# A feed-forward half woven into an attention loop, with silu by tanh

**Profile.** The page is one execution under the profiler, slowest core; times in us unless marked ns, Lnnn a source line. Parts: engine busy times, 40 slices in busy tenths (PEclk is TensorE's granted clock), DMA queues, the critical chain, the costliest instruction groups (busy, mean ns, idle before and its releaser), DMA issues.

```text
span 165.4 us, 5267 instructions
## 1 busy us (share of the span) xinstructions
PE 153.3 (93%) x2206; PEld 107.3 (65%) x2215; DVE 122.9 (74%) x354; ACT 79.1 (48%) x135; POOL 42.1 (25%) x62
## 2 busy tenths in 40 slices
PE   7978999999999999996798779999999999999993
PEld 5636768778788686675485555466784774565673
DVE  6589465899999888999679878759667583745562
ACT  1346698477443367984387735448203412302110
POOL 7833809900030003894510120330003000000000
PEclk9999999999999999999999999999999999999999
DMA  4989000000000000000000000000000000100001
GB/s 128 399 294 400 11 4 6 4 6 4 4 4 4 4 4 4 4 4 0 0 0 0 4 0 0 2 0 0 4 0 0 0 0 4 65 0 0 0 0 63
DMA packets 1895, 5.92 MB, mean 36 GB/s; under 512 B 208, under 2 KB 592, under 8 KB 1744
## 3 DMA queue, kind: packets, MB, share of 16 engines
q1 hardware_dynamic: 1152, 4.01, 6.6%
q10 hardware_dynamic: 720, 1.57, 2.6%
HBM read 5.06 MB, written 0.52 MB: 34 GB/s over the span
## 4 chain that ended last, share of the span: by engine, by line
PE 69%; DVE 17%; ACT 4%; issue 3%; POOL 2%; DMA 2%; another core or an unknown queue 0%; DVEq 0%; ACTq 0%
PE banks L1482 11%; PE banks L1504 11%; PE banks L1477 11%; PE banks L1360 7%; PE banks L1289 5%; PE banks L1258 4%; PE banks L1306 2%; DMA x_all<-in_x 2%; PE banks L1339 2%; DVE ffn_work L874 2%; DVE f_ah L877 2%; POOL rstd L303 2%; PE banks L1494 2%; PE banks L1325 2%; PE banks L1296 1%
## 5 line engine op out<-in xcount | busy, mean ns | idle before, releaser
L584 ACT ACTIVATE vz<-banks 128x512 f32<-128x512 f32 x20 | 11.8, 595 | 25.5 <-PE banks L1477 17.9
L1504 PEld LDWEIGHTS banks<-ews,vz 128*128 128x128 f32 x160 | 19.7, 192 | 4.5 <-issue 3.9
L991 DVE TENSOR_TENSOR vz<-vz,banks 128x512 f32<-128x512 f32 x20 | 13.7, 685 | 11.4 <-PE banks L1494 3.3
L1482 PE MATMUL banks<-nT,ews 128*128 128x512 f32 x40 | 20.5, 597 | 0.2
L1477 PE MATMUL banks<-nT,ews 128*128 128x512 f32 x40 | 20.2, 595 | 0.1
L1504 PE MATMUL banks<-ews,vz 128*128 128x128 f32 x160 | 20.1, 275 | 0.0
L1171 PE MATMUL banks<-idle 128*128 128x256 bf16 x131 | 18.8, 293 | 1.3 <-DVE idle L994 1.2
L982 DVE TENSOR_TENSOR vz<-vz,banks 128x512 f32<-128x512 f32 x20 | 13.5, 681 | 7.3 <-PE banks L1482 5.8
L1171 PEld LDWEIGHTS banks<-idle 128*128 128x128 bf16 x131 | 13.5, 105 | 5.3 <-DVE idle L994 1.2
L512 ACT ACTIVATE pT<-banks 128x768 f32<-128x768 f32 x16 | 12.6, 810 | 7.4 <-PE banks L1339 6.9
L300 POOL TENSOR_SCALAR ve<-mv 128x4 f32<-128x4 f32 x8 | 2.0, 248 | 54.6 <-DVE mv L737 54.5
(11 more groups left out here) (178 smaller groups left out, 314.5 us busy)
## 6 DMA issues: line engine op xcount, KB each, us to landing
ews<-in_ew SPq DMA_DIRECT2D x1, 1928.5 KB, 8.5
fws<-in_fw SPq DMA_DIRECT2D x1, 768.0 KB, 8.0
cT<-in_ctxT ACTq DMA_DIRECT2D x2, 256.0 KB, 5.5
x_all<-in_x SPq DMA_DIRECT2D x2, 256.0 KB, 4.7
lws<-in_lw ACTq DMA_DIRECT2D x1, 449.0 KB, 8.5
sels<-in_sel ACTq DMA_DIRECT2D x1, 320.0 KB, 8.8
a<-in_aw ACTq DMA_DIRECT2D x1, 256.0 KB, 5.1
out_x<-x_all SPq DMA_DIRECT2D x1, 256.0 KB, 2.0
```

The lines of the kernel that those rows point to most:

```text
L584: nc.scalar.activation(e_sil[:, k % 2, :], bank[hidden_bank(2 * k)][:, :], ACT.Silu)\
L991: V.tensor_tensor(e_h[:, u, :], e_t[:, u, :], spread_bank(spread_of(k))[:, :], ALU.mult).then_inc(sm["e_hr"], 1)
L1482: mm(bank[hidden_bank(2 * k + 1)][:, :], expert(k % NC)[1], nT4[:, k // NC, :], start=True, stop=True).then_inc(sm["e_up"], 1)
L1504: last = mm(bank[t][:, b * D:(b + 1) * D], e_h[:, u, b * S:(b + 1) * S], expert(c)[2], start=(c == 0 and (b == 0 or s == 1 and b == 2)), s ...
```

**Timings so far.**

| | before |
|---|---|
| time, median of 3 runs | 167.12 us (167.03 to 167.23) |
| the profiled execution: time, span | 167.12 us, 165.4 us |
| TensorE matmul, busy | 153.3 us, 93% |
| VectorE, busy | 122.9 us, 74% |
| ScalarE, busy | 79.1 us, 48% |
| granted TensorE clock | 1.0 |

**Computes.**

```python
x = x + tanh(g_xattn[0]) * L0_xattn(layernorm(x), ctx, ctx)   # causal, softmax
x = x + tanh(g_ffn[0])   * L0_ffn(layernorm(x))
x = x + tanh(g_xattn[1]) * L1_xattn(layernorm(x), ctx)        # head h sees keys h, h+16, ...
x = x + tanh(g_ffn[1])   * L1_ffn(layernorm(x))               # 16 experts, top 2, and a shared one

def L0_ffn(x):        # 128 -> 512 -> 128, weights rounded to -1, 0, 1 (times a scale)
    gate = silu(bitlinear(x, w_gate))     # bitlinear rounds each token's activations
    up = bitlinear(x, w_up)               # to 8 bits by its largest magnitude
    return bitlinear(gate * up, w_down)
```

**Patch.** Half 0's feed-forward calls move from behind the attention loop into it, between sequences 4 and 7, and so do the layer-1 projections, now ahead of them. Gate and up products become two calls (`ffn_gate`, `ffn_up`), with one bank each (4 and 5) for all sequences; half 0's transposed hidden values and down products use the same two banks. For half 0 silu is computed as (tanh(g/2) + 1) * g, with a factor of one half in the scale of the up product; the product with g is a new VectorE call, `gate_product`. All sequences now use the same banks for scores and for transposed scores (SPLIT is gone). VectorE's `ffn` is cut into `ffn_product` and `ffn_scale`. The lists of all engines are in a new order. Filler behind the loop is 81 matmuls, where 89 stood.

```diff
@@ banks and waits
         def group_max(n, p):
-            held = gmax[:, p, :] if n >= SPLIT else bank[2 * p][:, JW:JW + 2 * HG]
+            held = bank[2 * p][:, JW:JW + 2 * HG]
         def score_pair(n, p):
-            return 2 if n >= SPLIT else p
+            return p
         def down_bank(n):
-            return bank[7 if n >= HALF else 6 + n % 2]
+            return bank[7 if n >= HALF else 5]
         def gate_bank(n):
-            return bank[4 if n >= HALF else 1 + n % 2]
+            return bank[4]
         def up_bank(n):
-            return bank[5 if n >= HALF else 3 + n % 2]
+            return bank[5]
         def hT_bank(n):
-            return bank[7 if n >= HALF else 5]
+            return bank[7 if n >= HALF else 4]
...
             def score_masks(n, p):
-                if n == SPLIT and p == 0:
-                    pe.wait_ge(sm["proj_out"], J_V[1] + 1)
-                    pe.wait_ge(sm["w_mean"], 1)
-                elif n >= SPLIT:
-                    pe.wait_ge(sm["a_mx"], 4 * n + 2 * p)
-                elif n:
+                if n:
                     pe.wait_ge(sm["a_exp"], 2 * (n - 1) + p + 1)
...
             def transposed_masks(n, p):
-                if n >= SPLIT:
-                    pe.wait_ge(sm["a_exp"], 2 * (n - 1) + p + 1)
-                else:
-                    pe.wait_ge(sm["a_mid"], 2 * n + p + 1)
+                pe.wait_ge(sm["a_mid"], 2 * n + p + 1)
@@ silu by tanh in half 0 (ScalarE, VectorE)
-                nc.scalar.activation(f_sil[:, u, :], gate_bank(n)[:, :], ACT.Silu,
+                nc.scalar.activation(f_sil[:, u, :], gate_bank(n)[:, :], ACT.Silu if n >= HALF else ACT.Tanh,
                                      scale=f_deq[:, 0, bass.ds(n, 1)]).then_inc(sm["f_silr"], 1)
...
+            def gate_product(n):
+
+                dve.wait_ge(sm["f_silr"], n + 1)
+                V.scalar_tensor_tensor(f_sil[:, n % 2, :], f_sil[:, n % 2, :], 1.0, gate_bank(n)[:, :],
+                                       ALU.add, ALU.mult).then_inc(sm["f_gr"], 1)
@@ waits of the two products (TensorE)
+            def ffn_gate(n):
+
+                if n % HALF == 0:
+                    pe.wait_ge(sm["w_q"], 3)
+                    pe.wait_ge(sm["f_xqTs"], n // HALF + 1)
+                if 0 < n <= HALF:
                     pe.wait_ge(sm["f_hTs"], n)
-                if n >= HALF:
+                elif n:
                     pe.wait_ge(sm["f_silr"], n)
...
+            def ffn_up(n):
+
+                if n == 0:
+                    pe.wait_ge(sm["proj_out"], J_VO[1] + 1)
+                elif n <= HALF:
+                    pe.wait_ge(sm["f_res"], n)
+                else:
                     pe.wait_ge(sm["f_hr"], n)
@@ VectorE's list after the loop (new order)
             heads_out(B - 1)
+            ffn_residual(3)
+            ffn_stats(3)
+            aggregate(2, 0)
             residual(B - 2)
...
             layer1_normalize(2, n3, 0, 'n3r')
-            ffn(4, False)
             softmax3_args(0)
-            ffn(5, False)
+            x_quantize(1)
             softmax3_normalize(0)
-            ffn(6, False)
```

More of the change, by code:

```diff
@@ L236, in maxima_apart @@
         def maxima_apart(n, p):
-            return 2 * n + p < 2 * SPLIT - 1
+            return True
         def maxima(n, p):
@@ L610, in _ @@
             max_copy(0, 1)
+            exp(0, 1)
             k_copy(1)
+            half1_masked(0)
+            max_copy(1, 0)
+            xT_copy(1)
             weights_abs(0)
-            exp(0, 1)
-            max_copy(1, 0)
             weights_abs(1)
-            xT_copy(1)
-            half1_masked(0)
             exp(1, 0)
             weights_abs(2)
+            max_copy(1, 1)
             q_copy(1)
-            max_copy(1, 1)
             half1_masked(1)
             exp(1, 1)
-            half1_masked(2)
-            half1_masked(3)
             v_copy(1)
             max_copy(2, 0)
-            max_copy(2, 1)
             weights_scaled(0)
             exp(2, 0)
+            half1_masked(2)
+            max_copy(2, 1)
             exp(2, 1)
             weights_scaled(1)
+            weights_scaled(2)
             max_copy(3, 0)
             max_copy(3, 1)
-            weights_out(0)
+            layer1_copy(0)
+            half1_masked(3)
             exp(3, 0)
             exp(3, 1)
-            max_copy(4, 0)
-            weights_scaled(2)
-            weights_out(1)
+            weights_out(0)
+            layer1_copy(1)
+            weights_out(1)
+            kq_copy(0)
+            vo_copy(0)
+            kq_copy(1)
+            max_copy(4, 0)
+            max_copy(4, 1)
+            exp(4, 0)
+            exp(4, 1)
+            vo_copy(1)
+            xqT_copy(0)
             weights_out(2)
-            exp(4, 0)
-            max_copy(4, 1)
-            exp(4, 1)
             max_copy(5, 0)
+            act.wait_ge(sm['f_deqr'], 2)
+            silu(0)
+            max_copy(5, 1)
             exp(5, 0)
-            max_copy(5, 1)
             exp(5, 1)
+            hidden_scale(0)
+            hT_copy(0)
+            silu(1)
+            hidden_scale(1)
             max_copy(6, 0)
             max_copy(6, 1)
+            hT_copy(1)
             exp(6, 0)
+            silu(2)
             exp(6, 1)
+            hidden_scale(2)
+            hT_copy(2)
+            silu(3)
             max_copy(7, 0)
@@ L1040, in _ @@
             layer_stats(1, 1 // HALF)
+            weights_clipped(1)
+            weights_clipped(2)
+            residual(2)
+            layer_stats(2, 2 // HALF)
+            heads_out(3)
+            top(4, 0)
+            residual(3)
+            layer_stats(3, 0)
+            aggregate(1, 0)
+            top(4, 1)
+            split_max(4, 0)
+            split_max(4, 1)
+            x_normalize(0)
+            x_quantize(0)
+            top(5, 0)
             top(5, 1)
+            split_max(5, 0)
@@ L1042, in _ @@
             split_max(5, 1)
-            layer_stats(2, 2 // HALF)
-            layer_stats(3, 3 // HALF)
-            aggregate(1, 0)
+            heads_out(4)
+            dve.wait_ge(sm['w_deq'], 1)
+            gate_product(0)
+            ffn_product(0)
+            ffn_scale(0)
             top(6, 0)
-            heads_out(4)
+            top(6, 1)
             split_max(6, 0)
-            top(6, 1)
+            ffn_residual(0)
+            split_max(6, 1)
+            gate_product(1)
+            ffn_product(1)
@@ L1050, in _ @@
+            ffn_scale(1)
             dve.wait_ge(sm['x_bo'], 2)
             residual(4)
-            split_max(6, 1)
-            x_normalize(0)
+            layer_stats(4, 4 // HALF)
+            heads_out(5)
+            residual(5)
+            ffn_residual(1)
+            ffn_stats(0)
+            gate_product(2)
+            ffn_product(2)
+            ffn_scale(2)
             top(7, 0)
-            heads_out(5)
             split_max(7, 0)
@@ L1058, in _ @@
             split_max(7, 1)
[L1059 to L1062, removed]
+            ffn_residual(2)
+            ffn_stats(1)
+            ffn_stats(2)
+            gate_product(3)
+            ffn_product(3)
+            layer_stats(5, 1)
+            ffn_scale(3)
             heads_out(6)
@@ L1087, in _ @@
-            softmax3_args(0)
-            ffn(5, False)
-            softmax3_normalize(0)
-            ffn(6, False)
-            dve.wait_ge(sm['f_hstep'], STEPS2 * (HALF + 1))
+            softmax3_normalize(0)
+            ffn_product(4)
+            ffn_scale(4)
+            residual3(0)
+            ffn_product(5)
+            ffn_scale(5)
+            layer1_normalize(3, n4, 0, 'n4r')
             ffn_residual(4)
+            ffn_product(6)
+            ffn_scale(6)
+            ffn_product(7)
@@ L1582, in _ @@
             subtract_max(2, 0)
+            heads(1, 1)
+            score_masks(3, 0)
+            max_rows(2, 1)
+            transposed_masks(2, 1)
+            early_keys(2, 1)
+            late_keys(2, 1)
+            late_scores(3, 0)
+            early_scores(3, 0)
             subtract_max(2, 1)
+            y_proj(1)
+            layer1_proj(0)
             score_masks(3, 1)
@@ L1587, in _ @@
             heads(2, 0)
+            heads(2, 1)
+            max_rows(3, 0)
+            max_rows(3, 1)
             transposed_masks(3, 0)
@@ L1604, in _ @@
-            score_masks(4, 1)
             late_scores(4, 1)
             early_scores(4, 1)
+            y_proj(3)
+            keys_times_queries(0)
+            values_times_outputs(0)
+            keys_times_queries(1)
+            transposed_masks(4, 0)
+            max_rows(4, 0)
+            max_rows(4, 1)
+            transposed_masks(4, 1)
+            early_keys(4, 1)
+            late_keys(4, 1)
             early_keys(4, 0)
             late_keys(4, 0)
-            max_rows(4, 0)
-            heads(3, 0)
@@ L1625, in _ @@
             early_scores(5, 1)
+            xq_transposes(0)
+            heads(4, 0)
+            heads(4, 1)
```

(132 more changed lines are left out.)

413 lines of the change are left out of this document (163 added, 250 removed).

**After the run.** Run time went up by 3.0%.

| | before | after |
|---|---|---|
| time, median of 3 runs | 167.12 us | 172.28 us (172.25 to 172.38) |
| span of the profiled execution | 165.4 us | 170.7 us |
| last product of the attention loop ends | 61.6 us | 78.0 us |
| half 0's last down product starts | 76.58 us | 79.51 us |
| first expert product starts | 99.53 us | 102.61 us |

The kernel became slower: the ratio is 1.030, with a 95% interval of 1.025 to 1.036. The granted clock is 1.0 in both profiles.

The account below looks back on a forecast made before the run. TensorE and VectorE together bound the kernel until 60 us, then one serial chain per sequence. Last down product some 3 us earlier, about 1 us more before the experts, a little TensorE work: net about 2.5 less, 164.6 us, range 160.8 to 168.2.

Parts of the forecast that it names:

- the loop's end near 72 or 73 us: Attention loop with half 0's feed-forward work moved in: expected to end near 72 or 73 us instead of 61.
- VectorE's new work, some 11 us: In the attention loop: 2.17 us per sequence, 8.7 us for four, some 11 us with small scale steps, residuals and statistics.
- Half 0's last down product: End of half 0's feed-forward chain: expected at about 73 to 74 us, some 3 us earlier than before.
- From there to the first expert product: Stretch after half 0's last down product: 23 us, growing about 1 us through half 1's late normalization and quantization.
- The expert stage unchanged: From the first expert product on: unchanged, besides a little more TensorE work from two sequences' transposes and down products; no size.
- Filler as a second estimate: TensorE's filler: 33 matmuls leave, 25 return, saving 0.9 us; most of 1.56 us idle may go; same size as net.
- The strongest way to the other side: Attention loop: shared score banks serialize one pair's steps, VectorE's products delay maxima; loop end near 77, about 169.5 us; slower 0.25.

**Why the prediction was wrong.**

The prediction was 164.6 us, faster by 2.5; the kernel took 172.28 us, slower by 5.2, and outside the range of 160.8 to 168.2.

**The main cause.** The attention loop itself became slow, before any feed-forward work entered it. With the feed-forward part of half 0 put back behind the loop, and shared banks, projections and order left as in the change, the loop ended at 75.4 us instead of 61.6, and that kernel took 184.92 us. Weaving the feed-forward part into this slow loop cost the loop only 2.7 us more and brought the time down to 172.28. The weave pays 12.6 us in that loop, and the loop that makes room for it costs more.

**What slows the loop.** Three things came together, and the runs show a step for each, though every step also changed an order. Shared banks: by the new waits the scores of a sequence can't start until the previous sequence's exponential has left the bank, and the lists have to follow that. Shared banks alone, with tanh on the old kernel and the two pairs staggered, ended the loop at 67.1 us against 61.5 with tanh alone, and took 175.44 us against 168.06; 1.49 us of this was a stall of that kernel's own list, and TensorE waited for exponentials for only three times 0.18 us from 40 to 60 us. With the layer-1 projections, which had stood beside the serial feed-forward chain, and with the change's order up to sequence 4 the loop ended 3.9 us later (67.1 to 71.0); 3.8 of these were lost by sequence 4's first maxima, before four of the six projections, so how much of it is the projections is not shown. Both pairs passing each step together, so that the engines take turns, came with 4.4 us (71.0 to 75.4), in part perhaps the filler of the kernel that measured it. The turns themselves are plain in the same kernel without filler: VectorE waited 3.22 us for one sequence's scores, and TensorE then 1.98 us for their maxima. The pace says the same: the first pair's maxima of sequences 5 and 7 were 5.0 us per sequence apart before, 8.5 with the feed-forward part put back behind the loop and 9.6 in the change. How the 13.8 us split exactly is open; that they are there without any feed-forward work is measured.

**The step that failed: the loop's end near 72 or 73 us.** The prediction took the loop's old end, 61 us, and added VectorE's new work, some 11 us. The loop ended at 78.0 us. The first term was wrong: the old end holds for the old banks and order, and the diff itself showed that both change. The second was wrong in kind too. The new work is larger than was said, as one sequence keeps VectorE for 2.78 us (three big passes of 0.69, 0.75 and 0.69, and three small steps of 0.15 to 0.19), with residual and statistics 3.4, or 13.6 us for four; but it isn't added to the loop, since it falls into gaps in which VectorE would have waited up to 3.2 us for scores. In place of filler, the woven work lengthened the loop by 2.7 us. That VectorE's load isn't the main cost shows once more with the extra product removed, 170.27 us, still 3.3 above the 167.0 of the kernel before in the same comparison, and with two weight clippings on VectorE made 2.65 us shorter, 171.47 us, a difference from 172.28 that the intervals don't resolve.

**Half 0's last down product, forecast some 3 us earlier.** It came 2.9 us later, at 79.51 instead of 76.58 us, because the loop end moved by 16.4 us and only the 15.0 us between loop end and last down product shrank, to 1.5. The serial chain behind the loop was rightly seen as what could be won, and nearly all of it was won. But that stretch was no idle one: in the kernel before VectorE was busy for 4.79 and 4.69 of each 5 us from 65 to 75 us (the third busy figure of a row), so its work had to find room elsewhere.

```profile
65.00:70.00 5.00, 4.80 (x34) 3.07 (x34) 4.79 (x18) 4.39 (x8) 4.52 (x5) 1.00 0.01 3
70.00:75.00 5.00, 4.71 (x40) 3.58 (x38) 4.69 (x16) 4.25 (x7) 4.88 (x6) 1.00 0.02 3
```

**From there to the first expert product, 23 us and about 1 more.** It was 23.10 us against 22.95. This held, without the extra microsecond. But the forecast's own sum didn't quite close: 3 us earlier and 1 us more are 2 us, and the net was put at 2.5.

**The expert stage unchanged, but for a little TensorE work that slips behind its first product.** This term had no size, and it was 2.2 us: behind the first expert product stand 68.1 us instead of 65.9. Of TensorE's busy time there, 0.8 us are two more down products and 0.6 one more set of transposes, which the prediction had named, and 0.96 the logits, which it had not. TensorE is busy 64.84 of the first 64.93 us behind that point, so what is pushed there has nowhere to hide.

**Filler as a second estimate, 0.9 us, and most of the idle time gone.** Filler fell from 18.8 to 17.4 us of busy time, but TensorE's idle time over the span grew from 12.1 to 15.6 us (165.4 - 153.3 and 170.7 - 155.1). Counting filler says how much idle time was hidden, not whether the new order needs less of it.

**The strongest way to the other side** was named: shared banks put scores, maxima, transposed scores and exponentials in sequence, VectorE's extra products delay the maxima, the loop ends near 77 us, 169.5 us in all. The first half is near to what ran, and so is its loop end, with 78.0 measured; the extra products were the small part, 2.0 us of the time when they were left out. Its price fell short by 2.8 us, and the 2.2 us of the expert stage are not in it. What was wrong was to take it for the less likely case. The old pace was there to be read, 5.0 us per sequence with waits of VectorE of at most 0.26 us before its maxima, and by the old waits the scores needed only the previous maxima to be read, not the exponentials; with shared banks the best pace that a run showed was 6.2.

**What to carry to other kernels.**

When a change takes banks from a loop in order to bring other work into it, price the loop first, alone: write down which instruction now frees the bank for the next round's first product, add up the chain from there, and compare it with the pace that the trace shows. Here the woven work went into the loop's gaps and cost 2.7 us for 13.6 us of VectorE's time, but the loop had been full before, and the gaps came from slowing it. And work that slips behind the start of a stage in which TensorE is busy all the time can cost its full length, as 2.2 us did here.

**What the runs showed of the hardware.**

A VectorE instruction can be slow because of GpSimd, and its own row then shows it as a longer duration, with no wait in brackets. Two weight clippings took 3.40 us together (1.69 and 1.79 us, the records overlapping a little) while GpSimd's products ran, and 0.75 us together when they were moved ahead of those, to 36.60 us, where GpSimd was idle. The kernel after, VectorE and GpSimd:

```profile
38.17 3.40 DVE L777 TENSOR_SCALAR fq<-fq 128x512 f32<-128x512 f32 x2
```

```profile
38.02 3.27 POOL L342 TENSOR_TENSOR kb<-full,lws 128x512 f32<-128x512 f32 x2 [2.94 <-ACT full L449]
```

The Trainium skill, page "SBUF — State Buffer", section "SBUF: two separate sides", says that these two engines share a pair of ports, which a GpSimd instruction, or a VectorE one in a two-port mode or (against a GpSimd instruction that reads SBUF) with two inputs in SBUF, holds to its end, the other being blocked until then. The trace agrees in the durations: the clippings lasted 1.69 and 1.79 us, and GpSimd's two products beside them 1.56 and 1.77; which mode a clipping ran in, it doesn't show. Shortening them by 2.65 us gave no clear gain in time.

TensorE's clock fell in a wait of 2 us. With the feed-forward part behind the loop and no filler, TensorE was busy 0.08 of the 2.00 us from 58.50, with a granted clock of 0.94, and the next 2.50 us had 0.50, which is 1.2 GHz; the same kernel with 54 filler matmuls kept 1.0 and took 184.92 us instead of 186.68. In the woven kernel, in which the feed-forward products stand in these gaps, the clock was 1.00 in every stretch shown.
